# Graph layer, feed-forward stage: the residual x by an accumulating DMA, the output bias by a TensorE product

**Profiler page.** One profiled execution on the slowest core, in us unless ns is written; L12 is line 12 of the kernel. 1 busy time (PEld: TensorE's weight loads), 2 busy tenths in 40 slices (PEclk: granted clock), 3 DMA queues, 4 the chain that ended last, 5 costly groups with the idle time before them and its releaser, 6 DMA issues.

```text
span 5383.6 us, 21960 instructions
## 1 busy us (share of the span) xinstructions
PE 495.7 (9%) x2321; PEld 358.1 (7%) x2321; DVE 2815.6 (52%) x4394; ACT 2155.7 (40%) x2238; POOL 3571.7 (66%) x3609
## 2 busy tenths in 40 slices
PE   4520000000000000000077300000000000000005
PEld 2310000000000000000056200000000000000003
DVE  7627887887788778877776322222222222222214
ACT  3304444444444344444356443333333333333321
POOL 4666666666666666666554577777777777777765
PEclk8755555555555555555588655555555555555557
DMA  9975555555555555555422233232222222222223
GB/s 364 378 270 196 189 184 179 192 192 191 187 185 190 180 192 190 192 177 182 156 79 84 71 98 102 94 94 94 94 94 94 94 94 94 94 94 94 94 81 119
DMA packets 233339, 810.07 MB, mean 150 GB/s; under 512 B 66752, under 2 KB 93408, under 8 KB 183102
## 3 DMA queue, kind: packets, MB, share of 16 engines
q1 hardware_dynamic: 79484, 463.98, 23.1%
q0 software_dynamic: 139072, 331.82, 21.2%
q10 hardware_dynamic: 14722, 13.70, 0.8%
HBM read 455.06 MB, written 354.21 MB: 150 GB/s over the span
## 4 chain that ended last, share of the span: by engine, by line
issue 28%; POOL 26%; DVE 23%; another core or an unknown queue 7%; ACT 6%; PE 6%; ACTq 2%; DMA 1%; SPq 0%; POOLq 0%; DVEq 0%
POOL arena L641 26%; DVE arena L1697 7%; DVE ps L1582 4%; DVE ps L1680 3%; ACT ps L1029 3%; PE ps L1281 2%; PE ps L1227 1%; DVE ps L1688 1%; DVE arena L1876 1%; ACTq L1047 1%; PE ps L1270 1%; DVE arena L1633 1%; DVE ps L1657 1%; DVE arena L1663 1%
## 5 line engine op out<-in xcount | busy, mean ns | idle before, releaser
L641 POOL DMA_INDIRECT arena<-h_tab,idx x1568 | 1614.4, 1030 | 583.9 <-issue 554.7
L641 POOL DMA_INDIRECT arena<-kv_tab,idx x1568 | 1482.8, 946 | 776.4 <-issue 484.2
L1868 DVE SCALAR_TENSOR_TENSOR ps<-arena,keep,ps 128x128 f32<-128x128 f32 x98 | 42.9, 438 | 1686.8 <-issue 1318.6
L1158 ACT COPY ps<-arena 128x2048 f32<-128x2048 f32 x98 | 351.6, 3588 | 1134.1 <-DMA arena<-h_tab,idx 1134.1
L1062 ACT COPY arena<-arena 128x1024 f32<-128x1024 f32 x196 | 377.7, 1927 | 537.9 <-DVE arena L1697 366.2
L1582 DVE TENSOR_TENSOR_SCAN ps<-arena,ps 128x256 f32<-128x256 f32 (+2 forms) x584 | 501.8, 859 | 2.7 <-remote 2.7
L1697 DVE TENSOR_TENSOR_SCAN arena<-arena,ps 128x1024 f32<-128x1024 f32 x196 | 445.2, 2271 | 54.7 <-remote 24.0
L1165 ACT COPY arena<-arena 128x1024 f32<-128x1024 f32 x196 | 379.2, 1934 | 212.9 <-issue 140.3
L1876 DVE TENSOR_TENSOR_SCAN arena<-arena,ps 128x1024 f32<-128x1024 f32 x196 | 437.5, 2274 | 10.4 <-issue 0.5
L1029 ACT COPY ps<-arena 128x1024 f32<-128x1024 f32 x196 | 362.8, 1884 | 6.1
L641 POOL DMA_INDIRECT arena<-states,node_idx x196 | 193.6, 988 | 178.0 <-DVE node_idx L1813 93.5
(11 more groups left out here) (238 smaller groups left out, 2448.4 us busy)
## 6 DMA issues: line engine op xcount, KB each, us to landing
states<-arena SPq DMA_DIRECT2D x98, 1152.0 KB
q_edges<-arena SPq DMA_DIRECT2D x98, 1024.0 KB
arena<-q_edges SPq DMA_DIRECT2D x98, 1024.0 KB
states<-arena SPq DMA_DIRECT2D x98, 1024.0 KB
arena<-kv_tab,idx POOLq DMA_INDIRECT x1568
arena<-h_tab,idx POOLq DMA_INDIRECT x1568
kv_tab<-arena ACTq DMA_DIRECT2D x14, 896.0 KB
arena<-kv_tab SPq DMA_DIRECT2D x14, 448.0 KB, 4.9
```

Of the source, the lines that this page charges most:

```text
L641: pool.indirect_dma_start(to, None, tab, bass.IndirectOffsetOnAxis(ap=at, axis=0)).then_inc(done, 16)
L1158: nc.scalar.copy(rows_now, rows[k].rearrange("p b f -> p f b")).then_inc(rows_turned, 1)
```

**Timings so far.**

- median of 3 runs: 5386.1 us (5384.9 to 5408.39)
- profiled execution: 5385.76 us, span 5383.6 us
- busy in the whole span: PE 495.7 us, DVE 2815.6 us, ACT 2155.7 us, POOL 3571.7 us
- the stage (2703 to 2990 us of the span): PE 227.44 us, DVE 199.84 us, ACT 170.94 us, POOL 133.07 us
- granted TensorE clock in it: 0.50 in the first 13 us, then 0.86 to 0.92
- x load: SyncE, one of 14 groups at a time

**Reference program.**

```python
h = relu(layernorm(x))
# attention over edges: agg, per node
att = agg.reshape(n, NH * HD) @ Wo + bo
x1 = h + att
hn = layernorm(x1) * g2 + b2
ffn = gelu(hn @ W1 + bf1) @ W2 + bf2
x2 = x + (x1 + ffn)          # x: the program's input rows
h2 = relu(layernorm(x2))     # gathered by the next stage
```

**Change tried.** SyncE no longer loads x into `xg`, and GpSimd no longer adds. GpSimd issues a DMA that reads x from HBM and adds it into `nodes` in SBUF, once the normalised rows of the group are made. The products of ones and bf2 start both PSUM banks of the W2 output, and the W2 products accumulate on them. VectorE adds product and `nodes`. SyncE's load of the values waits for `agg_s` in place of `xb_s`. The gates of other loads and stores are as before.

```diff
--- before.py
+++ after.py
@@ -431,7 +431,6 @@
         sg = cC.two(G, RW)
         beside = Carve(arena)
         beside.at = cB.at
-        xg = beside.two(G, HID)
         vg = beside.two(G, HID)
         qg = cC.two(G, HID)
         top_c = cC.two(G, NH)
@@ -440,7 +439,6 @@
         rden = cC.two(G, NH)
         xT = cC.two(GW)
         gT = cC.two(FC, GW)
-        xb = cC.two(G, HID)
         hn2 = cC.take(G, HID)
         gelu_load = cC.take(1)
         h2b = cC.two(G, HID)
@@ -453,9 +451,10 @@
         sg_in, ng_in = sem2("sg_in"), sem2("ng_in")
         attend_s = sem("attend_s")
         low1_s, w_cs, num_s, agg_s = (sem(n) for n in ("low1_s", "w_cs", "num_s", "agg_s"))
-        (aggT_ps, aggT_s, att_ps, x1_s, hn2_s, hnT2_ps, hnT2_s, ff1_ps, gelu_s, ff2_ps, xsum_s, xb_s, x2_s,
+        x_added = sem2("x_added")
+        (aggT_ps, aggT_s, att_ps, x1_s, hn2_s, hnT2_ps, hnT2_s, ff1_ps, gelu_s, ff2_ps, x2_s,
          h2_s) = (sem(n) for n in ("aggT_ps", "aggT_s", "att_ps", "x1_s", "hn2_s", "hnT2_ps", "hnT2_s",
-                                   "ff1_ps", "gelu_s", "ff2_ps", "xsum_s", "xb_s", "x2_s", "h2_s"))
+                                   "ff1_ps", "gelu_s", "ff2_ps", "x2_s", "h2_s"))
 
         h0_s = sem("h0_s")
         h2_stored = sem2("h2_stored")
@@ -491,7 +490,6 @@
         out_stored = sem("out_stored")
 
         LAST_DMAS = 3
-        NG_DMAS = 2
         LAST = (BATCHES - 1) % 2
         BW = 16 * B
         GWAIT = 16 * G
@@ -544,13 +542,6 @@
                 sp.sem_inc(zeroed, 1)
 
 
-            def load_x(g, k, to, done):
-                if last_group(g):
-                    for (p0, p1), n, rows_x in last_parts(a["x"]):
-                        sp.dma_start(to[k][p0:p1, 0:n, :], rows_x).then_inc(done[k], 16)
-                else:
-                    sp.dma_start(to[k], by_group(a["x"], g)).then_inc(done[k], 16)
-
             q_rows = by_step(q_edges)
             for t in range(Q_RING):
                 sp.wait_ge(qs_out[t], 32 * G)
@@ -579,9 +570,8 @@
                 for k in range(2):
                     g = i * 2 + k
                     if not first:
-                        sp.wait_ge(xb_s, g - 1)
+                        sp.wait_ge(agg_s, g - 1)
                         settle(sp)
-                    load_x(g, k, xg, ng_in)
                     sp.dma_start(vg[k], by_group(kv_tab, g)[:, :, HID:2 * HID]).then_inc(ng_in[k], 16)
                     if not (first or isinstance(g, int) and g < 4):
                         store_h2(g - 4, k)
@@ -891,11 +881,13 @@
 
             def add_x(g, k):
 
-                pool.wait_ge(x1_s, g + 1)
-                nc.gpsimd.tensor_tensor(xb[k], nodes[:, bass.ds(g * G, G), :], bf2[:].unsqueeze(1).to_broadcast([P, G, HID]), ALU.add)\
-                    .then_inc(xsum_s, 1)
-                pool.wait_ge(xsum_s, g + 1)
-                nc.gpsimd.tensor_tensor(xb[k], xb[k], xg[k], ALU.add).then_inc(xb_s, 1)
+                pool.wait_ge(hn2_s, g + 1)
+                settle(pool)
+                if last_group(g):
+                    for (p0, p1), n, rows_x in last_parts(a["x"]):
+                        pool.dma_start(nodes[p0:p1, LASTG * G:LASTG * G + n, :], rows_x, accum_op=ALU.add).then_inc(x_added[k], 16)
+                else:
+                    pool.dma_start(nodes[:, bass.ds(g * G, G), :], by_group(a["x"], g), accum_op=ALU.add).then_inc(x_added[k], 16)
 
             def group_c(i, first):
                 for k in range(2):
@@ -1274,12 +1266,16 @@
             def ffn2(g, k, between):
 
                 pe.wait_ge(gelu_s, g * FC + FC)
+                flat = two_banks(4 * k + 2)[0]
+                for f0, f1 in ((0, 4 * HID), (4 * HID, GW)):
+                    nc.tensor.matmul(flat[:, f0:f1].rearrange("p (j f) -> p j f", f=HID), ones[0:1, :],
+                                     bf2[0:1, :].unsqueeze(1).to_broadcast([1, (f1 - f0) // HID, HID]), start=True, stop=False)
                 for j in range(G):
                     if between and j == FFN_COLUMNS:
                         norm_T(g + 1, 1 - k)
                     for c in range(FC):
                         done = nc.tensor.matmul(two_banks(4 * k + 2)[1][j], gT[k][:, c, j * HID:(j + 1) * HID], w2[:, c, :],
-                                                start=(c == 0), stop=(c == FC - 1))
+                                                start=False, stop=(c == FC - 1 and j in (3, G - 1)))
                 done.then_inc(ff2_ps, 1)
 
             def group_c(i, first):
@@ -1789,7 +1785,7 @@
                 if not (isinstance(g, int) and g < 3):
                     norm_scale(dve, lnC[1], g - 2, rstd3[1 - k], nmr3[1 - k])
                 dve.wait_ge(w_cs, n)
-                dve.wait_ge(ng_in[k], i * 16 * NG_DMAS + 16 * (NG_DMAS + (LAST_DMAS - 1 if last_group(g) else 0)))
+                dve.wait_ge(ng_in[k], i * 16 + 16)
                 states = sg[k][:, :, 0:HID].rearrange("p j (h d) -> p j h d", d=HD)
                 nc.vector.tensor_tensor(states, states, w[0].unsqueeze(3).to_broadcast([P, G, NH, HD]), ALU.mult)\
                     .then_inc(attend_s, 1)
@@ -1822,12 +1818,13 @@
                 settle(dve)
                 norm_stats(dve, lnC[0], g + 1, [column(nodes, g * G + j) for j in range(G)])
 
-            def add_ffn(g, k):
+            def add_ffn(g, k, added):
 
                 dve.wait_ge(ff2_ps, g + 1)
-                dve.wait_ge(xb_s, g + 1)
+                dve.wait_ge(x_added[k], added)
                 tiles = two_banks(4 * k + 2)[0].rearrange("p (j f) -> p j f", j=G)
-                nc.vector.tensor_tensor(nodes[:, bass.ds(g * G, G), :], tiles, xb[k], ALU.add).then_inc(x2_s, 1)
+                here = nodes[:, bass.ds(g * G, G), :]
+                nc.vector.tensor_tensor(here, tiles, here, ALU.add).then_inc(x2_s, 1)
                 dve.wait_ge(x2_s, g + 1)
                 settle(dve)
                 norm_stats(dve, lnC[1], g + 1, [column(nodes, g * G + j) for j in range(G)])
@@ -1840,7 +1837,7 @@
                         add_attention(g - 1, 1 - k)
                     attend(g, k, i, not (first and k == 0))
                     if not first:
-                        add_ffn(g - 2, k)
+                        add_ffn(g - 2, k, i * 16)
                     if not last_group(g):
                         loop_maxima(g + 1, 1 - k, i + k)
             loop_maxima(0, 0, 0)
@@ -1849,7 +1846,7 @@
             norm2(2 * PAIRS - 1, 1, 2 * PAIRS - 1)
             norm_scale(dve, lnC[1], 2 * PAIRS - 2, rstd3[1], nmr3[1])
             for k in range(2):
-                add_ffn(2 * PAIRS - 2 + k, k)
+                add_ffn(2 * PAIRS - 2 + k, k, 16 * (PAIRS + (LAST_DMAS - 1) * k))
                 norm_scale(dve, lnC[1], 2 * PAIRS - 1 + k, rstd3[k], nmr3[k])
```

**Estimate beforehand.** It took the chain of waits through TensorE and ScalarE, not GpSimd, as the bound. Gains of 3 us (middle groups) and 4.1 us (first), against 4.5 us lost in the last three, gave about -3 us: 5382 us, range 5364 to 5404.

**Outcome.** About level: a run takes 0.25% more time than it did.

The changed kernel took 5404.99 us (median of 42 runs, 5387.25 to 5421.02), beside 5390.23 us for the kernel before (median of 42). The ratio is 1.0025, 95% interval 1.0017 to 1.0033. So it is slower by about 13 us, on the side that was not forecast.

The account below looks back on a forecast made before the run.

Parts of the forecast that it names:

- the gains and losses of the attention and feed-forward stage cancelling: Attention and feed-forward stage, about 300 of 5384 us: gains from removed additions against the bias product's cost, about -3 us.
- that wait of 1.6 us: Transposes amid the W2 products wait for VectorE's rows, slowed by GpSimd's additions; removing the additions frees about 1.6 us.
- at no cost in eleven groups: Eleven middle groups: freed wait and bias product cancel, 6.25 against 6.33 us; perhaps 0.3 us gained per group, 3 us in all.
- a group in which VectorE was slow: Group read for the wait: VectorE's scaling took 3.11 us beside the second addition, against 1.88 us alone.
- The price of the product: Bias product in TensorE's chain: 896 columns, put at 1.52 us from four W1 records with as many columns.
- The gain of the additions: Removing GpSimd's additions: 4.1 us gained in the first group, a wait of about 1.6 us freed in middle ones.
- The first group: First group of the stage, where VectorE ends last: scaling falls from 6.01 to 1.88 us, gaining 4.1 us.
- The accumulating DMA: Transfer adding x into nodes: given no term, having a whole group's period before use; issue as short as a gather's.
- The strongest counter-case named: Bias product adds 1.52 us in all fourteen groups, or accumulating transfer delays gathers: 5407 us or more; slower given 0.14.

**Why the prediction was wrong.**

It said 5382 us, a hair faster, with the gains and losses of the attention and feed-forward stage cancelling; measured was a ratio of 1.0025 (1.0017 to 1.0033), 13 us slower.

**Main cause.** The product of ones and bf2 stands in TensorE's chain, right behind its wait for the fourth GELU, and reads one row. Without it the changed kernel took 5354.19 us, on a chip where the kernel before took 5384.23 us: the removed additions, with the x that now comes by DMA, are worth 30 us (by the interval of the ratio, 0.9916 to 0.9958, 23 to 45 us). The product takes that back and more, in two parts. As 896 columns of TensorE's time in each of 14 groups it costs 25 us: made from all 128 rows it brought the kernel to 5379.42 us. And in its one-row form it costs a further 18 us or so (5384.23 x 1.0025 = 5397.7 against 5379.42), because the granted clock falls to half more often. Each part is good to some 10 to 14 us; the two ratios behind the second, 1.0017 to 1.0033 and 0.9976 to 1.0007, do not meet. Put into the kernel before alone, with one addition left on GpSimd and no accumulating DMA, the product gave a ratio of 1.0028 (1.0016 to 1.0039), level with the whole change: it makes the kernel slower by itself.

**Which step failed.** The prediction read the stretch of the W2 products in the middle groups, 6.33 us for forty records in place of 4.73 us, as TensorE waiting for VectorE's normalised rows, which GpSimd's additions delayed. Removing the additions was to free that wait of 1.6 us, and the bias product was to take its place, at no cost in eleven groups. There was no such wait in those groups. The stretch is the clock's. The kernel before, PE alone, in that same stretch:

```profile
2771.70:2775.10 3.40, 3.38 (x16) 0.50 0.45 160
2775.10:2778.00 2.90, 2.90 (x28) 1.00 0.28 59
```

TensorE was busy for 3.38 of these 3.40 us, at half the clock. Half of that time, 1.7 us, is lost, which is about the difference between 6.33 and 4.73 us. The forty records also stand ahead of the transposes in TensorE's order, so a wait of the transposes would open a gap behind them and could not stretch them. And the prediction rested on a group in which VectorE was slow. That holds in three of the ten middle groups of the kernel before; in the other seven the scaling took 1.88 us and the forty records took 6.2 to 7.7 us all the same. One of the seven, with the rows ready at 2819.29 us, 2.1 us ahead of the transposes:

```profile
2814.39 7.14 PE L1281 MATMUL ps<-w,arena 128*128 128x128 f32 x40 [4.84 <-ACT arena L1115]
...
2817.41 1.88 DVE L1778 TENSOR_SCALAR arena<-nodes,arena 128x128 f32 x7 [0.18 <-DVE arena L254]
...
2821.37 0.93 PE L1261 MATMUL ps<-ident,arena 128*128 128x128 f32 x7
```

In the kernel with neither additions nor bias product a middle group still showed 6.36 us, with the rows ready 1.6 us ahead. So there was no idle time within the forty records to hide a product in. The idle time stood ahead of them, before the fourth GELU: 3.23 us in the group of 6.33 us, 4.84 us in the one above. In the group of 6.33 us the rows were ready only 0.4 us ahead of their transposes, so there the two limits lay close together; a look at the clock of that stretch, or at one more group, could tell them apart.

What TensorE did before the clock fell can be read in the same trace. Ahead of the W2 products of the ten middle groups it stood idle for 3.2 to 5.7 us, and the clock was at 0.50 as they began. Ahead of those of the first group it stood idle for 1.6 us and of the last three for 1.1 us, and the clock was at 1.00. The Trainium skill, page "TensorE: Matmul & The Clock Gate", section "HAM oscillation — how this bites in real kernels", describes a kernel whose clock drops anew in every tile because TensorE waits between bursts of products. By that the trace agrees: the clock of the kernel before fell to 0.50 once in each of the ten middle groups, behind the long waits.

**The price of the product.** It was put at 1.52 us a group, from W1 products of as many columns. Its own time was 1.77 us at the full clock, near enough; in middle groups where the half clock met it it took up to 3.35 us. What was missed is the clock behind it: in the last groups of before the clock was 1.00 throughout, and with the one-row product it fell to 0.50 for over 3 us in each, after no more than 1.1 us of idle time, so that a group took 20.05 us and not 16.9 us. With all 128 rows and the same 1.77 us the group took 18.23 us. Read in windows of 0.5 us, the clock fell to half in ten of the fourteen groups before, in all fourteen after, in six with 128 rows and in seven without the product. Over the stage the granted clock was 0.89 before, 0.87 after, 0.93 with 128 rows and 0.93 without the product. Reckoned by these (length times one minus the clock), half clock costs 33 us before, 41 us after and 21 us with 128 rows. Each is an upper bound, since it also counts half clock while TensorE was idle. The difference, 41 - 21 = 20 us, stands against 24 us between the two stages' spans (317.61 and 293.86 us) and 18 us between the medians.

**The gain of the additions.** The prediction gave them 4 us in the first group and, in the middle ones, only the wait that was not there. The first group was right: VectorE's scaling fell from 6.01 to 1.88 us. But without additions and without bias product the stage was 274.21 us long against 299.79 us, 25.6 us less. TensorE's busy time in it fell by 7.2 us (239.86 to 232.67 us) for the same 1380 products, which is the clock's share. The other 18.4 us are idle time of TensorE, the first group's 4 us among them. Why the waits of the middle groups became shorter was not traced. Nor was it taken apart what each addition and the load contribute. The kernel before with the one-row product and one addition was only 2 us (by the ratios) to 7 us (by the medians) slower than the one with no addition and the accumulating DMA, so next to that product the second addition and the DMA matter little, and the terms of 30, 25 and 18 us need not add up in other combinations.

**What held.** The accumulating DMA costs nothing that shows. It takes GpSimd about 0.98 us to issue, where a gather's record takes 0.94 us, lands 5.2 us later, and is needed a group later; with all its transfers in place the kernel without bias product was the faster by 0.6%. The strongest counter-case named, the product's time added in all fourteen groups, was the right mechanism as far as it went, 25 us measured against 21 us. Its total, 21 us slower, lies near the measured 13 us only because the two terms that it lacked, the larger gain of 30 us and the clock's 18 us, partly cancel. That the forecast of 5382 us missed by no more than 0.4% is luck of the same kind.

**What would have been better.** With the one-row product issued one wait earlier, before the fourth GELU, the kernel took 5353.46 us, a ratio of 0.9945 (0.9925 to 0.9965): the whole gain of the change, at no cost for the bias that shows. There too the clock was 0.93 with a one-row product, and fell to half in seven groups, as many as without the product. So a one-row product does not cost clock wherever it stands; behind the wait for the GELU it did.

What stays open is which property of the 128-row product keeps the clock. Its stationary operand was the identity and not ones, so that rows read and products with values other than zero changed together.

**What to carry to other kernels.**

Before a stretched group of matmuls is put down to a wait, look at the granted clock of that very stretch, and at the order of the engine's instructions: only what comes behind a wait can be late by it. Check more than one group. A small product that is added to a chain is priced twice, by its columns and by what it does to the clock behind it. Put it where TensorE would stand idle anyhow, here before the wait for the last activation. If it must follow a wait, compare a form that reads all rows: here that was 18 us better than one row, though it still cost 25 us.

**What was not expected of the hardware.**

A product that reads one row takes as long as one of 128 rows (1.77 us both at the full clock, for 896 columns in four records), but the granted clock behind it differs. In the last groups it fell to 0.50 with one row and stayed at 1.00 with 128. The product in the timeline, of the changed kernel and of the one with 128 rows; the bracket is TensorE's idle time before it:

```profile
2992.24 1.77 PE L1271 MATMUL ps<-bf,ones 1*128 1x512 f32 x4 [1.10 <-ACT arena L1107]
```

```profile
2937.03 1.77 PE L1271 MATMUL ps<-bf,ident 128*128 128x512 f32 x4 [1.10 <-ACT arena L1107]
```

With the one-row form behind the wait for the GELU the stage ran at a mean clock of 0.87; issued ahead of that wait, at 0.93.

GpSimd's additions can stretch VectorE's scaling of SBUF rows to three times its duration, 6.01 against 1.88 us in the first group, and 4.03 us with one addition. The scaling loses about as long as the additions take: 4.1 us beside two of 2.08 and 1.77 us, 2.15 us beside one of 1.77 us. The Trainium skill, page "GPSIMD Engine Reference", section "1. Specifications", says that GpSimd's SBUF interfaces are shared with VectorE, and that they contend with VectorE's instructions in a 2-port mode or with two SBUF inputs. This case's traces agree that VectorE is slowed beside GpSimd; which of the two conditions the scaling meets they do not show.
